# Running row maxima, two duties between GpSimd, ScalarE and VectorE, the first norm's order, and an earlier half of the expert logits

**Profiler page.** How to read it: one execution, slowest core, us unless ns; L and a number is a source line. 1 busy time by engine, 2 the same in 40 slices (tenths; PEclk the granted TensorE clock), 3 DMA queues, 4 the chain that set the end, 5 groups by cost and what they waited for, 6 DMA issues and landing times.

```text
span 1080.0 us, 14969 instructions; the slowest of 8 cores (1072.2 to 1080.0 us)
## 1 busy us (share of the span) xinstructions
PE 994.5 (92%) x4824; PEld 768.2 (71%) x4824; DVE 761.6 (71%) x1834; ACT 570.0 (53%) x1175; POOL 403.8 (37%) x443
## 2 busy tenths in 40 slices
PE   2999999999999999999999868899979999999868
PEld 1776777777777777777777545678866888876647
DVE  7767878878878788788788889744672336728752
ACT  4526777777677677777677746822022011217610
POOL 3124646647557557457465131500240000024310
PEclk9999999999999999999999967989999999998969
DMA  8052134343342433433332543255002021125001
GB/s 255 1 127 79 50 84 109 89 100 85 97 100 77 104 101 95 99 74 98 93 90 70 126 122 116 88 177 196 30 1 78 1 78 78 59 65 140 26 1 39
DMA packets 39468, 94.44 MB, mean 87 GB/s; under 512 B 13502, under 2 KB 14558, under 8 KB 39390
## 3 DMA queue, kind: packets, MB, share of 16 engines
q1 hardware_dynamic: 39102, 92.43, 31.1%
q0 software_dynamic: 288, 1.05, 0.3%
HBM read 47.09 MB, written 10.44 MB: 53 GB/s over the span
## 4 chain that ended last, share of the span: by engine, by line
PE 70%; DVE 16%; issue 3%; ACT 3%; DMA 2%; SPq 2%; POOL 2%; ACTq 0%; DVEq 0%
PE banks L854 16%; PE banks L1936 14%; PE banks L733 9%; PE banks L593 5%; PE banks L681 5%; DVE prob L709 3%; PE banks L460 2%; PE banks L2170 2%; DVE banks L620 2%; PE banks L2275 2%; PE banks L1926 2%; SPq L645 1%; PE banks L2244 1%; PE banks L880 1%; PE banks L1873 1%
## 5 line engine op out<-in xcount | busy, mean ns | idle before, releaser
L693 ACT ACTIVATE banks<-banks 128x512 f32<-128x512 f32 (+3 forms) x384 | 184.1, 479 | 121.5 <-PE banks L681 111.6
L854 PE MATMUL banks<-xt_hi,wq 128*128 128x512 f32 x672 | 235.6, 398 | 1.2 <-DVE vst L979 1.2
L709 DVE TENSOR_TENSOR prob<-banks,prob 128x512 fp32r<-128x512 f32 (+3 forms) x384 | 210.7, 549 | 16.2 <-ACT prob L702 16.0
L733 PE MATMUL banks<-prob,vst 128*66 128x512 f32 (+3 forms) x768 | 204.4, 349 | 9.1 <-ACT y_out L748 8.2
L702 ACT CAST prob<-banks 128x512 fp32r<-128x512 f32 (+3 forms) x384 | 185.0, 482 | 8.7
L666 POOL TENSOR_SCALAR_AFFINE_SELECT prob<-prob 128x256 fp32r<-128x256 f32 x224 | 99.9, 447 | 220.0 <-DVE prob L709 219.3
L620 DVE CUSTOM_DVE_ANT_0 banks<-banks,mask_max 128x128 f32<-128x128 f32 (+3 forms) x256 | 127.8, 500 | 52.8 <-PE banks L593 51.1
L593 PE MATMUL banks<-kst,qst 96*128 96x512 f32 (+3 forms) x384 | 140.3, 365 | 10.3 <-DVE m_part L620 4.5
L733 PEld LDWEIGHTS banks<-prob,vst 128*66 128x66 f32 x768 | 101.8, 141 | 63.0 <-DVE prob L709 13.3
L681 PE MATMUL banks<-qst,kst 98*128 98x512 f32 (+3 forms) x384 | 139.2, 363 | 7.7 <-DVE prob L709 7.1
L854 PEld LDWEIGHTS banks<-xt_hi,wq 128*128 128x128 f32 x672 | 124.8, 189 | 22.9 <-issue 1.4
(11 more groups left out here) (272 smaller groups left out, 1750.8 us busy)
## 6 DMA issues: line engine op xcount, KB each, us to landing
wq_raw<-w_qkv_dram SPq DMA_DIRECT2D x24, 512.0 KB, 3.6
X<-x_in_dram SPq DMA_DIRECT2D x8, 1024.0 KB, 9.4
qst<-srcq_hi SPq DMA_DIRECT2D x64, 128.0 KB, 2.3
kst<-srck_hi SPq DMA_DIRECT2D x64, 128.0 KB, 2.4
w_raw<-w_base_dram SPq DMA_DIRECT2D x12, 512.0 KB, 5.5
qst<-srcq_lo SPq DMA_DIRECT2D x32, 128.0 KB, 2.3
kst<-srck_lo SPq DMA_DIRECT2D x32, 128.0 KB, 2.4
y<-y_out SPq DMA_DIRECT2D x64, 64.0 KB, 2.1
```

Of the source, the lines that this page charges most:

```text
L693: act.activation(scores, scores, ACT.Exp, scale=SCALE_A).then_inc(SA.exp_done, 1)
L709: dve.tensor_tensor(phl[1][:, u % HA.ring, 0:q1 - q0], main_bank(u)[:, 0:q1 - q0], raw(phl[0][:, u % HA.ring, 0:q1 - q0]), ALU.subtract).t ...
L733: mm = pe.matmul(y_bank_a[:, q0 - half * HALF:q1 - half * HALF], vst[:, kt, value_slot(g, j), :], phl[s][:, u % HA.ring, 0:q1 - q0], start ...
L854: mm = pe.matmul(o, a, x, start=start, stop=stop)
```

**Starting point.**

| | before |
|---|---|
| time, median of 3 | 1082.46 us (1082.01 to 1083.19) |
| profiled execution | 1082.07 us, span 1080.0 us on its slowest core (cores 1072.2 to 1080.0) |
| TensorE matmul busy | 994.5 us (92%) |
| VectorE | 761.6 us (71%) |
| ScalarE | 570.0 us (53%) |
| GpSimd | 403.8 us (37%) |
| chain that ended last | TensorE 70%, VectorE 16%, issue 3%, ScalarE 3% |

**Reference program.**

```
x = x + attn_a(layernorm(x))     # causal, 32 heads of 32, plus an adapter of 10 learned keys/values
x = x + ffn(layernorm(x))        # dense 1024x1024 + 8 experts of rank 16, weighted by sparsemax(logits)
x = x + attn_b(layernorm(x))     # 8 heads of 16
x = x + ffn(layernorm(x))

attn_a:  scores = where(causal, q k^T / sqrt(hd), -inf);  y = softmax(scores) v
         y = y + gating[0] * softmax(q ak^T / sqrt(C)) av;  return y w_proj^T
ffn:     weights = sparsemax(x W_router^T + b);  h = x lora_A
         return x W_base^T + b_base + einsum(h, weights, lora_B)
```

**Modification.** Five things are changed. (1) The row maxima of a first half of the keys are the initial value of the masked reduction of the second half, so the combining instruction and its semaphore fall away; the order of the 12 pieces is another, with pieces of the same sizes in the same places. (2) In the adapter GpSimd, not VectorE, multiplies the reciprocal by the gate; the clearing of `av` goes from one GpSimd memset to two ScalarE instructions, one in slot 7 and one in slot 8. (3) GpSimd, not ScalarE, makes the high copies of the attended rows of the groups 0 to 6. (4) The first norm loads its first two tiles each by itself, and its steps stand in another order on ScalarE and VectorE. (5) The logits and hidden rows of the first 512 rows stand ahead of the last two tiles' transposes of the norm, those of the other 512 behind them.

```diff
-        order = ((4, 1), (5, 1), (6, 0), (7, 0), (7, 1), (6, 1), (3, 0), (1, 0), (4, 0), (0, 0), (5, 0), (2, 0))
-        self.max = [(t, h * HALF, min((h + 1) * HALF, (t + 1) * P), t if h == 0 else 4 + t) for t, h in order]
+        order = ((0, 0), (1, 0), (4, 0), (5, 0), (6, 0), (2, 0), (7, 0), (5, 1), (7, 1), (4, 1), (3, 0), (6, 1))
+        self.max = [(t, h * HALF, min((h + 1) * HALF, (t + 1) * P), t if h or t < 4 else 4 + t) for t, h in order]
+        self.first_part = {t: order.index((t, 0)) for t in range(4, 8)}
...
+        def act_first_norm_step(act, t):
+            if t == 0:
+                act_first_norm_root(act, 0)
+            if 1 <= t <= TT:
                 act.wait_ge(ln_shift, t)
+                if t >= 3:
+                    act.wait_ge(ln_tr, t - 2)
                 act.activation(xn[:, (t - 1) % 2, :], X[:, t - 1, :], ACT.Identity, bias=rs[:, 3, t - 1:t],
                                scale=rs[:, 2, t - 1:t]).then_inc(ln_xn, 1)
+            if t + 1 < TT:
+                act_first_norm_root(act, t + 1)
+            if t >= 2:
+                act.wait_ge(ln_tr, t - 1)
+                act.copy(norm_to(0, 0, t - 2), norm_bank(t - 2, True)).then_inc(ln_hi, 1)
+        def dve_first_norm_step(dve, t):
+            if 1 <= t <= TT:
+                dve_norm_scale(dve, 0, t - 1)
+            for ahead in ((0, 1) if t == 0 else (t + 1,)):
+                if ahead < TT:
+                    dve.wait_ge(*((x_first, 16) if ahead == 0 else (x_ld[ahead // 2], 16)))
+                    dve_norm_statistics(dve, 0, ahead)
+            if t >= 3:
+                dve_norm_lo(dve, 0, t - 3, True)
...
-            sp_load_x(sp, x_in.rearrange("(t p) c -> p t c", p=P))
+            rows_by_tile = x_in.rearrange("(t p) c -> p t c", p=P)
+            sp.dma_start(X[:, 0, :], rows_by_tile[:, 0, :]).then_inc(x_first, 16)
+            sp.dma_start(X[:, 1, :], rows_by_tile[:, 1, :]).then_inc(x_ld[0], 16)
+            sp_load_x(sp, rows_by_tile, (1, 2, 3))
...
-                pe.wait_ge(SA.m_ready, 4 * g + j)
+                pe.wait_ge(SA.max_used, HA.items * (4 * g) + max_index(j - 1, HA.n - 1, first) + 1)
...
             if k1 == (qt + 1) * P:
+                least = LOWEST
+                if k0:
+                    least = m_part[:, j % 2, 4 + qt:5 + qt]
+                    dve.wait_ge(SA.max_used, HA.items * hb + max_index(j, HA.first_part[qt], first) + 1)
                 dve.tensor_tensor_reduce(out=scores, in0=scores, in1=mask_max[:, HALF - (k1 - k0):HALF], scale=1.0,
-                                         scalar=LOWEST, op0=ALU.add, op1=ALU.max, accum_out=to).then_inc(SA.max_used, 1)
+                                         scalar=least, op0=ALU.add, op1=ALU.max, accum_out=to).then_inc(SA.max_used, 1)
             else:
                 dve.tensor_reduce(to, scores, AX.X, ALU.max).then_inc(SA.max_used, 1)
-            if i == HA.n - 1:
-                lo, n2 = 4, 4
-                dve.wait_ge(SA.max_used, HA.items * hb + n + 1)
-                dve.tensor_tensor(m_part[:, j % 2, lo:lo + n2], m_part[:, j % 2, lo:lo + n2],
-                                  m_part[:, j % 2, 8:8 + n2], ALU.max).then_inc(SA.m_ready, 1)
...
                 dve.tensor_reduce(total, e, AX.X, ALU.add).then_inc(ad_sum, 1)
-                dve.wait_ge(ad_sum, 2 * t + 1)
-                dve.reciprocal(total, total).then_inc(ad_sum, 1)
-                dve.wait_ge(ad_sum, 2 * t + 2)
-                dve.tensor_scalar(inv, total, gate[:, 0:1], None, ALU.mult).then_inc(ad_rec, 1)
+                dve.wait_ge(ad_sum, t + 1)
+                dve.reciprocal(inv, total).then_inc(ad_rec, 1)
...
-            g = av_group(k, 2)
-            if g is not None and g < G - 1:
-                act_adapter_hi(act, g)
...
-        def pool_adapter_zero(pool):
-            for j in range(4):
-                pool.wait_ge(SA.stk_in[j], 96 * G)
-            pool.wait_ge(asc_out, 16 * G)
-            pool.memset(raw(av[:]), 0.0).then_inc(av_zero, 1)
+        def act_adapter_zero(act, s):
+            if s == 0:
+                for j in range(4):
+                    act.wait_ge(SA.stk_in[j], 96 * G)
+                act.wait_ge(asc_out, 16 * G)
+            act.activation(av[:, s], ident[:].unsqueeze(1).broadcast_to([P, G, P]), ACT.Copy, scale=0.0).then_inc(av_zero, 1)
...
                 pool.wait_ge(ad_rec, t + 1)
+                pool.tensor_scalar(inv, inv, gate[:, 0:1], None, ALU.mult).then_inc(ad_gate, 1)
+                pool.wait_ge(ad_gate, t + 1)
                 pool.tensor_tensor(e, e, inv.unsqueeze(2).broadcast_to([P, NH, AK]), ALU.mult).then_inc(ad_p, 1)
-            g = av_group(k, 3)
+            g = av_group(k, 2)
             if g is not None and g < G - 1:
-                pool.wait_ge(ad_hi, g + 1)
-                pool.tensor_tensor(xt[1][:, g, :], y_sum[:, g, :], raw(xt[0][:, g, :]), ALU.subtract).then_inc(ad_lo, 1)
+                pool.wait_ge(ad_y, g + 1)
+                pool.tensor_copy(xt[0][:, g, :], y_sum[:, g, :]).then_inc(ad_split, 1)
+                pool.wait_ge(ad_split, 2 * g + 1)
+                pool.tensor_tensor(xt[1][:, g, :], y_sum[:, g, :], raw(xt[0][:, g, :]), ALU.subtract).then_inc(ad_split, 1)
...
         def pe_proj(pe):
-            pe.wait_ge(ad_lo, G - 1)
+            pe.wait_ge(ad_split, 2 * (G - 1))
             pe_dense(pe, PROJ)
...
         def pe_ffn(pe):
-            pe.wait_ge(f_lo, 2)
-            pe.wait_ge(SD.added, 2 * TT)
-            pe_lora_in(pe, 0, xt, T, 4)
+            pe_lora_in(pe, 0, xt, T, 4, (1,))
             pe_dense(pe, FFN)
...
                 pe_b_project(pe, K_, (0,))
+            else:
+                pe.wait_ge(f_lo, 2)
+                pe.wait_ge(SD.added, 2 * TT)
+                pe_lora_in(pe, 0, xt, T, 4, (0,))
             for t in (TT, TT + 1):
                 pe_norm_step(pe, d.norm, t)
```

More of the change, by code:

```diff
@@ L307, in build_program @@
         early_proj, early_act, early_dve = sem("early_proj"), sem("early_act"), sem("early_dve")
-        x_ld = [sem(f"x_ld{t}") for t in range(4)]
+        x_first, x_ld = sem("x_first"), [sem(f"x_ld{t}") for t in range(4)]
         ln_stat, ln_scale, ln_root, ln_xn = sem("ln_stat"), sem("ln_scale"), sem("ln_root"), sem("ln_xn")
@@ L317, in __init__ @@
                 self.max_ready, self.max_used = sem(f"{n}max_ready"), sem(f"{n}max_used")
-                self.m_ready, self.mh_done = sem(f"{n}m_ready"), sem(f"{n}mh_done")
+                self.mh_done = sem(f"{n}mh_done")
                 self.st_ready, self.exp_done = sem(f"{n}st_ready"), sem(f"{n}exp_done")
@@ L354, in build_program @@
         ad_pt, ad_phi, ad_plo = sem("ad_pt"), sem("ad_phi"), sem("ad_plo")
-        ad_yin = sem("ad_yin")
-        ad_mm, ad_y, ad_hi, ad_lo, ad_lo_last = (sem(n) for n in ("ad_mm", "ad_y", "ad_hi", "ad_lo", "ad_lo_last"))
+        ad_yin, ad_gate = sem("ad_yin"), sem("ad_gate")
+        ad_mm, ad_y, ad_split = sem("ad_mm"), sem("ad_y"), sem("ad_split")
+        ad_hi_last, ad_lo_last = sem("ad_hi_last"), sem("ad_lo_last")
         class DenseSems:
@@ L445, in act_norm_step, with act_first_norm_root @@
                 act.copy(norm_to(i, 0, s), norm_bank(s, alone)).then_inc(ln_hi, 1)
-            if i == 0 and 1 <= t <= tiles:
+        def act_first_norm_step(act, t):
+            if t == 0:
+                act_first_norm_root(act, 0)
+            if 1 <= t <= TT:
                 act.wait_ge(ln_shift, t)
+                if t >= 3:
+                    act.wait_ge(ln_tr, t - 2)
                 act.activation(xn[:, (t - 1) % 2, :], X[:, t - 1, :], ACT.Identity, bias=rs[:, 3, t - 1:t],
                                scale=rs[:, 2, t - 1:t]).then_inc(ln_xn, 1)
+            if t + 1 < TT:
[3 more added lines that the diff above has]
+                act.copy(norm_to(0, 0, t - 2), norm_bank(t - 2, True)).then_inc(ln_hi, 1)
+        def act_first_norm_root(act, t):
+            act.wait_ge(ln_stat, LN_STAT * (t + 1))
+            act.activation(rs[:, 1, t:t + 1], rs[:, 0, t:t + 1], ACT.Sqrt).then_inc(ln_root, 1)
+        def dve_first_norm_step(dve, t):
[7 more added lines that the diff above has]
+                dve_norm_lo(dve, 0, t - 3, True)
         def pe_norm_step(pe, i, t, alone=False):
@@ L518, in act_start @@
             for t in range(TT + 2):
-                act_norm_step(act, 0, t, alone=True)
+                act_first_norm_step(act, t)
                 if t in FIRST_WEIGHTS_AT:
@@ L528, in dve_start @@
             dve.tensor_copy(ident16[:], ident[:])
[L529 to L532, removed]
+            for t in range(TT + 3):
+                dve_first_norm_step(dve, t)
             dve.wait_ge(at_hi, 1)
@@ L1252, in pool_a_group @@
                         a_result_add(pool, g - 1)
-                        pool_adapter_zero(pool)
                     if k == LAST_RESULT:
@@ L1412, in dve_a @@
             dve_adapter_y(dve, G - 1, rden[:])
-            dve.wait_ge(ad_hi, G)
+            dve.wait_ge(ad_hi_last, 1)
```

(36 more changed lines are left out.)

**Forecast.** The prediction took TensorE to bound the kernel (92% busy, 70% of the chain). Its terms, 6 us, 3 us, 1.5 us and 1.5 us off, summed to 12 us: 1070.5 us, range 1064 to 1077.

**Outcome.** Change in run time: -1.6%.

| | before | after |
|---|---|---|
| time, median | 1082.49 us (1082.01 to 1083.19) | 1065.57 us (1064.56 to 1065.99) |
| ratio after to before | | 0.9842 (95%: 0.9825 to 0.9859) |
| span of the profiled execution's slowest core | 1080.0 us | 1062.8 us |
| VectorE busy | 761.6 us | 740.6 us |
| GpSimd busy | 403.8 us | 413.6 us |

What follows compares the result with a forecast made beforehand.

Steps and rivals of the forecast that it cites:

- the attention: In the attention VectorE loses 32 combining instructions of 0.16 us, 5.1 us; TensorE waits only now and then: 3 us off.
- the logits: Behind the output projection, half the logits and hidden rows move forward into 5.8 us of TensorE's idle time: 6 us off.
- The last group: Last group: gate's product leaves VectorE, masked reduction shortens, GpSimd's copies cost against that: 1.5 us off in sum.
- GpSimd's copies: Last group: GpSimd needs 3.44 us for each of seven attended rows, 24 us; the projection waits for the last.
- the masked reduction's 2.02 us: Last group: the reduction lay 2.02 us in the chain beside the memset and shortens by about 1.4 us.
- The first norm: First norm starts on half the 6.83 us load, but TensorE's early products soon fill its steps: 1.5 us off.
- The feared way to a slower kernel: Initial value lengthens 128 second-half reductions by 0.1 us on the chain, GpSimd's copies hold VectorE up: 1086 us; slower 0.03.

**Why the prediction was right, and which term was too small.**

The forecast was 1070.5 us (1064 to 1077); the kernel took 1065.57 us against 1082.49, 16.9 us less where 12 had been summed up. The direction and the places were right; one term was mis-sized by more than a factor of two. That the time still lies inside the range is in part luck: the attention gave some 5 us more than its term, the logits some 1 to 2 us less.

**The main cause is the combining instruction's wait for GpSimd, in the attention.** For each head one small VectorE instruction combined the row maxima of the two halves of the keys. The forecast took 32 of them at 0.16 us off VectorE and gave 3 us of the time for it. In the attention, from the end of the first norm to the last group, the kernel gained 8.3 us (7.6 by each core's own length of it), and the kernel before with the edit of the maxima alone took 1074.46 us against 1083.29 (8.8 us). The 0.16 us were read from one row of the last group, where GpSimd had nothing to do just then; over the kernel the instruction took 0.594 us in the mean and 1.196 at most (least, median and most: 161/436/1196 ns). Its operands lie in SBUF, and it ended together with an instruction of GpSimd that had begun 0.1 us before it (213.05 + 1.20 and 212.94 + 1.29 us). The low part of the softmax weights stood behind it in VectorE's order and came over 1 us late, and TensorE's next weight load waited 0.84 us. That is paid only where TensorE has no slack: some 0.35 us for the first of a group's four heads and 0.65 for the fourth, nothing for the third with its 0.91 us.

This was shown by putting a 128x4 instruction back into the changed kernel, with a result that nobody reads. At the old place, with the old wait ahead of it, the attention went from 565.6 back to 573.1 us a core, of 573.2 before; the kernel lost 9.1 us (ratio to before 0.9926 against 0.9842), and a group of four heads took 75.6 us instead of 74.6, of 75.85 before. At the same place without that wait it began 0.1 us sooner, together with GpSimd's instruction, took 0.16 us in nearly all fourth heads, and only the first heads lost their 0.35 us. Earlier in the head, where it seldom met GpSimd (0.164 us in the median), the kernel took 1066.73 us. So neither VectorE's work nor TensorE's way to the maxima was the price. Of the 1.23 us that a group gained, 0.25 do not come back with the instruction; they stay open.

The Trainium skill, "SBUF — State Buffer", section "Who interferes with whom", says that a VectorE instruction with two SBUF inputs contends with a GpSimd instruction that reads SBUF, over a pair of ports that one of them holds alone, and that the order of issue decides which one is blocked. The traces agree: issued second, it took 1.20 us; issued together with GpSimd's it took 0.16 us, and GpSimd's 1.33 instead of 1.29. Over eight cores and four kernels all 435 such instructions that began with over 0.25 us of a GpSimd instruction still to run lasted to its end, within 0.03 us; of 13 with one input in PSUM that began so, none took over 0.164 us.

**The earlier half of the logits** was forecast at 6 us: half of the experts' logits and hidden rows would fill TensorE's idle time beside the last two tiles' norm. The stage from the projection to the second attention gained 4.0 to 4.6 us, and with that half put back alone, projection, norm and hidden rows took 3.9 to 5.8 us longer. The mechanism is as forecast: the two waits of 3.22 and 2.59 us filled, one of 2.62 us new where 2 had been said, and the transposes no longer at half pace (16 in 1.91 us, where eight had taken 1.97). Nothing was given back inside the dense layer.

**The last group** was forecast at 1.5 us, as a gain from the gate's product and the clearing that leave VectorE and GpSimd, less the cost of the copies that GpSimd takes over. It gained 1.6 to 2.0 us, but this sum hides two larger terms. GpSimd's copies do cost, in the way forecast: its seven rows make the chain from 666 to 692 us, the projection waits 5.28 us for the last, and with the copies back on ScalarE the projection started 2.25 us sooner (median of eight cores; the kernel took 1063.5 us). Not forecast was that the last row would meet VectorE's work on the weights and take 5.2 us instead of 3.4. So gate and clearing together must have given some 4 us (about 2 and 2); that is worked out from the sum, no run measured them apart. The forecast also named a wrong holder there. It put the masked reduction's 2.02 us down to the memset that clears `av`, beside it. The timeline of before has one more instruction:

```profile
628.65 2.37 POOL L1150 TENSOR_TENSOR y<-y,y_low 128x1024 f32<-128x1024 f32 x1 [10.90 <-DMA d_col<-y_out]
...
630.17 2.63 DVE L1548 TENSOR_SCALAR a_s<-a_s,gate 128x32 f32<-128x32 f32 x1
630.95 1.80 POOL L1604 MEMSET av<- 128x2048 f32 x1
630.97 2.02 DVE L620 CUSTOM_DVE_ANT_0 banks<-banks,mask_max 128x128 f32<-128x128 f32 x1
```

By these rows it was the gate's product, 0.24 us in its later tiles, that stood behind GpSimd's addition and then its memset (it ended at 632.80 us, the memset at 632.75), and the reduction stood behind it in VectorE's order. The two of those eight products that met GpSimd took 2.63 and 1.61 us. No run took the product or the memset away alone.

**The first norm**, whose first two tiles are now loaded each by itself, was forecast at 1.5 us and gave 1.6: its statistics began 2.5 us sooner (5.0 us against 7.5, median of the eight cores), but the chain of after shows a load that lands only at 11.1 us in front of the later ones. No run measured this part alone.

**The feared way to a slower kernel** was that the initial value, read from memory, would lengthen 128 reductions by 0.1 us on the chain. It lengthened them by 54 to 78 ns, 8.1 us of VectorE's time, but VectorE waits for TensorE ahead of these very reductions (9.7 us of idle time before the 32 of 512 columns), so little of it lies on the chain: the masked reductions made 22 us of the chain before and 4 us after.

**What to carry to other kernels.**

A tiny VectorE instruction on SBUF operands took 0.16 to 1.20 us here, by what GpSimd was doing at that moment, and what it cost in the end was decided by who waits for the instruction behind it: take its length from the spread over the whole kernel, at the stage where it acts, and not from one quiet row. Where such an instruction can be folded into others, even at 60 ns for each of four, the shorter queue can be worth more than its busy time says. Before work goes to an idle engine, divide the stretch it has by its time per piece: 3.4 us a row on GpSimd, against the 3.2 us in which the rows came before the change (2.8 us after it), turned an idle engine into the one that the next stage waited for.

**What the runs showed of the hardware that was not expected.**

- Whether a 128x4 VectorE instruction takes 0.16 or 1.2 us was decided by 0.1 us of its start: at the same time as GpSimd's product of 1.29 us it went first; started 0.1 to 0.2 us after it, it lasted until that product's end.
- The same meeting holds up GpSimd: beside two subtractions of VectorE with all operands in SBUF, a copy of 1.04 us took 2.04 us and a subtraction of 2.4 us took 3.20, on all eight cores.
- A 128x32 VectorE product by a value per partition, 0.24 us elsewhere, took 2.63 us beside two GpSimd instructions, an addition and then a memset, and ended 0.05 us behind the second.
- The initial value from memory lengthens a masked reduction by 54 to 78 ns, about the same for 128 and 512 columns.
